# Second attention: the order of work inside one tile step, engine by engine

**Profiler page.** One profiled execution on the slowest core, in us unless ns is written; L12 is line 12 of the kernel. 1 busy time (PEld: TensorE's weight loads), 2 busy tenths in 40 slices (PEclk: granted clock), 3 DMA queues, 4 the chain that ended last, 5 costly groups with the idle time before them and its releaser, 6 DMA issues. The chain is left out here.

```text
span 1668.3 us, 37746 instructions
## 1 busy us (share of the span) xinstructions
PE 1513.7 (91%) x13904; PEld 1216.0 (73%) x13912; DVE 905.4 (54%) x3195; ACT 729.8 (44%) x1975; POOL 300.3 (18%) x383
## 2 busy tenths in 40 slices
PE   6899999999999999999599999948898989888987
PEld 5568888888888888888365656527677777766776
DVE  5336545454545454545322222226778787767786
ACT  2322222222222222222232232338788888878885
POOL 2011201111010101010440000002333233223333
PEclk9999999999999999999799999968999999999999
DMA  4009400000000000000243232248889998888996
GB/s 119 0 7 86 105 9 8 8 6 7 3 9 3 9 2 10 0 13 1 88 118 114 76 114 76 83 119 230 251 251 259 257 265 258 237 257 232 262 257 200
DMA packets 214008, 183.80 MB, mean 110 GB/s; under 512 B 83275, under 2 KB 203749, under 8 KB 211420
## 3 DMA queue, kind: packets, MB, share of 16 engines
q1 hardware_dynamic: 208494, 169.54, 39.0%
q0 software_dynamic: 5376, 12.44, 2.6%
HBM read 103.63 MB, written 78.14 MB: 109 GB/s over the span
## 5 line engine op out<-in xcount | busy, mean ns | idle before, releaser
L1564 ACT ACTIVATE a1Pm<-a1Pm,a1nmx 128x256 f32<-128x256 f32 x512 | 255.6, 504 | 0.0
L1626 DVE CUSTOM_DVE_ANT_0 a1Pm<-a1ps_S,a1Sb 128x256 f32<-128x256 f32 x512 | 195.9, 420 | 77.6 <-issue 61.2
L775 DVE TENSOR_TENSOR a0AT<-a0ps_AM,mask 128x384 f32<-128x384 f32 x256 | 124.9, 549 | 192.0 <-PE a0ps_AM L595 191.8
L780 DVE TENSOR_TENSOR a0MT<-a0ps_AM,mask 128x384 f32<-128x384 f32 x256 | 138.3, 554 | 87.4 <-PE a0ps_AM L616 86.8
L1559 ACT ACTIVATE a1Rt<-a1ps_R 128x384 f32<-128x384 f32 x264 | 127.9, 485 | 111.1 <-PE a1ps_R L1424 78.3
L1443 PE MATMUL a1ps_T<-ident,a1Pm 128*128 128x128 f32 x1024 | 158.9, 278 | 0.3 <-ACT a1Pm L1564 0.3
L1169 DVE TENSOR_TENSOR f1hid<-f1ge,f1ps_b 128x512 f32<-128x512 f32 x80 | 55.0, 687 | 192.0 <-PE f1ps_b L1102 184.4
L614 PE MATMUL a0ps_AM<-a0AT 128*128 128x256 f32 x512 | 152.9, 380 | 0.0
L1424 PE MATMUL a1ps_R<-rel_st,a1stk 72*128 72x192 bf16 x528 | 91.7, 257 | 65.0 <-ACT a1Rt L1559 49.2
L579 PE MATMUL a0ps_qk<-xnT_all,a0w_in 128*128 (+1 forms) x512 | 138.3, 393 | 2.0 <-PEq L151 1.3
L722 ACT ACTIVATE a0qk<-a0ps_qk 128x512 f32<-128x512 f32 x128 | 76.4, 597 | 116.5 <-PE a0ps_qk L579 116.5
(11 more groups left out here) (249 smaller groups left out, 2988.9 us busy)
## 6 DMA issues: line engine op xcount, KB each, us to landing
skew<-a1Rt SPq DMA_DIRECT2D x132, 384.0 KB, 5.0
a1Sb<-skew SPq DMA_DIRECT2D x131, 384.0 KB, 5.6
a1stk<-parts_q SPq DMA_DIRECT2D x51, 192.0 KB
a1stk<-parts_k SPq DMA_DIRECT2D x51, 192.0 KB
f1w<-in_L_ffn_w_kernel SPq DMA_DIRECT2D x16, 344.0 KB, 2.9
f1w<-in_L_ffn_w_kernel SPq DMA_DIRECT2D x16, 320.0 KB, 3.2
f1wo<-in_L_ffn_wo_kernel SPq DMA_DIRECT2D x16, 320.0 KB, 4.2
slots<-zeros SPq DMA_DIRECT2D x8, 512.0 KB, 15.0
```

The costliest lines, as they stand in the source:

```text
L775: nc.vector.tensor_tensor(AT[i][h][:, :], ps_AM[i][h][:, 0:HB], mask[:, :], ALU.mult).then_inc(A_ready, 1)
L780: nc.vector.tensor_tensor(MT[i][h][:, :], ps_AM[i][h][:, 0:HB], mask[:, :], ALU.mult).then_inc(M_ready, 1)
L1564: nc.scalar.activation(Pm[:, place(h), :], Pm[:, place(h), :], ACT.Exp, bias=nmx[it][:, h:h + 1], scale=-1.0, accum_out=den[it][:, h:h + 1 ...
L1626: nc.vector.tensor_tensor_reduce(out=Pm[:, place(h), :], in0=ps_S[hp % 2][:, n, :], in1=bias_of(it, hp, n), scale=-1.0, scalar=3.0e38, op0 ...
```

**Old kernel.**

- time, median of 3 runs (lowest to highest): 1667.84 us (1659.12 to 1680.68)
- profiled execution: its time, its span: 1669.93 us, 1668.3 us
- mean granted TensorE clock: 0.972
- busy in the span: PE, DVE, ACT, POOL: 91%, 54%, 44%, 18%
- busy in 1300 to 1400 us: PE, DVE, ACT, DMA share: 91.28, 79.92, 85.29 us, 0.92
- busy in 1400 to 1500 us: PE, DVE, ACT, DMA share: 86.55, 74.21, 79.47 us, 0.89
- starts of the copy of x for a batch (L1722), one per two steps: 1334.21, 1367.21, 1399.14, 1434.10 us

**Task.**

```python
dist = jnp.clip(idx[None, :] - idx[:, None], -R, R) + R      # R = 64
pe_k = rel_emb_k[dist]
pe_v = rel_emb_v[dist]
score = jnp.einsum('bhqd,bhkd->bhqk', q, k) + jnp.einsum('bhqd,qkd->bhqk', q, pe_k)
attn = jax.nn.softmax(score, axis=-1)
ctx = jnp.einsum('bhqk,bhkd->bhqd', attn, v) + jnp.einsum('bhqk,qkd->bhqd', attn, pe_v)
x = x + ctx @ W_out + b_out + ffn
```

**Change tried.** Each engine's step is written out as one list of calls instead of a loop over pairs of heads with conditions. The calls are the same; their order changes on TensorE, ScalarE and VectorE. On the issuing engine one wait is added: queries of the next batch are loaded only after the key scores of the step before.

```diff
@@ TensorE
-                    for hp in range(HP):
-                        key_scores(s, it, par, hp)
-                        rel_scores(s + 1, nit, npar, hp)
-                        if hp >= LAG:
-                            transposes(s, hp - LAG)
-                        elif behind >= 1:
-                            transposes(s - 1, hp + HP - LAG)
-                        if it == 1 and hp == 1:
-                            project_qk(r * 2 + par + 2)
-                        if behind >= 2 and hp == 1:
-                            project_out(s - 2)
-                        if behind >= 1:
-                            if hp == 2:
-                                reciprocals(s - 1)
-                            if hp in (3, 5):
-                                rel_values(s - 1, prev_b, pit, hp - 3)
-                                rel_values(s - 1, prev_b, pit, hp - 2)
-                            if hp == 4:
-                                for q in range(QUAD):
-                                    weigh(s - 1, prev_b, pit, q)
-                            if hp == 7:
-                                folds(s - 1)
-                        if it == 0 and hp == 7:
-                            project_v(r * 2 + par)
+                    key_scores(s, it, par, 0)
+                    rel_scores(s + 1, nit, npar, 0)
+                    if behind >= 1:
+                        transposes(s - 1, 6)
+                    key_scores(s, it, par, 1)
+                    if behind >= 1:
+                        transposes(s - 1, 7)
+                    rel_scores(s + 1, nit, npar, 1)
+                    if it == 1:
+                        project_qk(b + 2)
+                    key_scores(s, it, par, 2)
+                    rel_scores(s + 1, nit, npar, 2)
+                    if behind >= 2:
+                        project_out(s - 2)
+                    if behind >= 1:
+                        rel_values(s - 1, prev_b, 1 - it, 0)
+                        rel_values(s - 1, prev_b, 1 - it, 1)
+                    transposes(s, 0)
+                    rel_scores(s + 1, nit, npar, 3)
+                    key_scores(s, it, par, 3)
+                    transposes(s, 1)
+                    if behind >= 1:
+                        reciprocals(s - 1)
+                        rel_values(s - 1, prev_b, 1 - it, 2)
+                        rel_values(s - 1, prev_b, 1 - it, 3)
+                    key_scores(s, it, par, 4)
+                    key_scores(s, it, par, 5)
+                    rel_scores(s + 1, nit, npar, 4)
+                    transposes(s, 2)
+                    transposes(s, 3)
+                    rel_scores(s + 1, nit, npar, 5)
+                    if behind >= 1:
+                        for q in range(QUAD):
+                            weigh(s - 1, prev_b, 1 - it, q)
+                    rel_scores(s + 1, nit, npar, 6)
+                    key_scores(s, it, par, 6)
+                    transposes(s, 4)
+                    transposes(s, 5)
+                    rel_scores(s + 1, nit, npar, 7)
+                    key_scores(s, it, par, 7)
+                    if it == 0:
+                        project_v(b)
+                    if behind >= 1:
+                        folds(s - 1)
@@ ScalarE
-                    for hp in range(HP):
-                        keep_R(s + 1, hp)
-                        exponentials(s, it, hp)
-                        if hp % 2 == 0:
-                            if hp >= LAG:
-                                keep_T(s, it, hp - LAG)
-                            elif behind >= 1:
-                                keep_T(s - 1, 1 - it, hp + HP - LAG)
-                        if behind >= 1 and hp == 2:
-                            keep_rdT(s - 1)
-                        if it == 1 and hp == 1:
-                            keep_qk(nc, act, front, ps_p, bias_q, bias_k, r * 2 + par + 2)
+                    keep_R(s + 1, 0)
+                    if behind >= 1:
+                        keep_T(s - 1, 1 - it, 6)
+                    keep_R(s + 1, 1)
+                    exponentials(s, it, 0)
+                    if it == 1:
+                        keep_qk(nc, act, front, ps_p, bias_q, bias_k, b + 2)
+                    exponentials(s, it, 1)
+                    keep_R(s + 1, 2)
+                    keep_R(s + 1, 3)
+                    exponentials(s, it, 2)
+                    if behind >= 1:
+                        keep_rdT(s - 1)
+                    keep_T(s, it, 0)
+                    exponentials(s, it, 3)
+                    keep_R(s + 1, 4)
+                    keep_T(s, it, 2)
+                    keep_R(s + 1, 5)
+                    exponentials(s, it, 4)
+                    exponentials(s, it, 5)
+                    keep_R(s + 1, 6)
+                    keep_T(s, it, 4)
+                    keep_R(s + 1, 7)
+                    exponentials(s, it, 6)
+                    exponentials(s, it, 7)
@@ VectorE
-                    for hp in range(HP):
-                        add_scores(r, i, hp)
-                        if hp == 0:
-                            if behind >= 2:
-                                divide(s - 2)
-                            if it == 1:
-                                keep_v(r * 2 + par)
...
-                        if hp == 7 and behind >= 2:
-                            combine(s - 2)
+                    if behind >= 2:
+                        divide(s - 2)
+                    if it == 1:
+                        keep_v(b)
+                    add_scores(r, i, 0)
+                    if behind >= 1:
+                        keep_T(s - 1, 1 - it, 7)
+                        invert(s - 1, 1 - it)
+                    add_scores(r, i, 1)
+                    if behind >= 1:
+                        pick_diagonal(s - 1, 1 - it, 0)
+                    add_scores(r, i, 2)
+                    if behind >= 2:
+                        add_y(s - 2)
+                    if behind >= 1:
+                        pick_diagonal(s - 1, 1 - it, 1)
+                    add_scores(r, i, 3)
+                    keep_T(s, it, 1)
+                    if behind >= 1:
+                        pick_diagonal(s - 1, 1 - it, 2)
+                    if behind >= 2:
+                        combine(s - 2)
+                    add_scores(r, i, 4)
+                    add_scores(r, i, 5)
+                    if behind >= 1:
+                        pick_diagonal(s - 1, 1 - it, 3)
+                    keep_T(s, it, 3)
+                    add_scores(r, i, 6)
+                    keep_T(s, it, 5)
+                    add_scores(r, i, 7)
@@ SyncE
                     if it == 0:
+                        if s > 0:
+                            sp.wait_ge(sm["S_done"], s * HP)
                         stack_queries(sp, front, parts, r * 2 + par + 1, 1 - par)
```

More of the change, by code:

```diff
@@ L1502, in step @@
                     nit, npar = tile_of(i + 1)
-                    pit = 1 - it
+                    b = r * 2 + par
+                    prev_b = b - (1 if it == 0 else 0)
                     behind = tiles_behind(r, i)
-                    prev_b = r * 2 + par - (1 if it == 0 else 0)
-                    for hp in range(HP):
-                        if it == 0 and hp == 0:
-                            pe.wait_ge(keys_in[par], (r + 1) * KSTACK)
-                        key_scores(s, it, par, hp)
-                        if it == 1 and hp == 0:
-                            pe.wait_ge(queries_in[npar], (r + 1 + (1 if i == 3 else 0)) * QSTACK)
-                        rel_scores(s + 1, nit, npar, hp)
-                        if hp >= LAG:
-                            transposes(s, hp - LAG)
-                        elif behind >= 1:
-                            transposes(s - 1, hp + HP - LAG)
-                        if it == 1 and hp == 1:
-                            project_qk(r * 2 + par + 2)
-                        if behind >= 2 and hp == 1:
-                            project_out(s - 2)
-                        if behind >= 1:
-                            if hp == 2:
-                                reciprocals(s - 1)
-                            if hp in (3, 5):
-                                rel_values(s - 1, prev_b, pit, hp - 3)
-                                rel_values(s - 1, prev_b, pit, hp - 2)
-                            if hp == 4:
-                                for q in range(QUAD):
-                                    weigh(s - 1, prev_b, pit, q)
-                            if hp == 7:
-                                folds(s - 1)
-                        if it == 0 and hp == 7:
-                            project_v(r * 2 + par)
@@ new lines, in step @@
+                    if it == 0:
+                        pe.wait_ge(keys_in[par], (r + 1) * KSTACK)
+                    key_scores(s, it, par, 0)
+                    if it == 1:
+                        pe.wait_ge(queries_in[npar], (r + 1 + (1 if i == 3 else 0)) * QSTACK)
+                    rel_scores(s + 1, nit, npar, 0)
```

(1 more changed line is left out.)

**Forecast.** No engine alone filled the second attention; handshakes and a DMA loop of relative scores were taken to set its 16.5 us step. Saving 0.65 us a step over 32 steps, about 21 us, gave 1668 - 21 = 1647 us, range 1622 to 1674.

**Effect.** The edit saved 1.1% of the run time.

| | before | after |
|---|---|---|
| median (lowest to highest) | 1669.64 us (1659.12 to 1680.68) | 1654.01 us (1648.02 to 1656.21) |
| ratio after / before | | 0.9891, 95% interval 0.9853 to 0.9930 |
| profiled span | 1668.3 us | 1646.3 us |
| one step, from the starts of the copy of x | 16.70 us | 15.98 us |
| granted TensorE clock, 1200 to 1600 us | 0.99 | 1.00 |

The change makes the kernel 1.1% faster. The step time is the distance between the fourth and the sixteenth copy of x, divided by 24 steps: (1603.02 - 1202.20) / 24 and (1578.14 - 1194.52) / 24. The difference, 0.72 us, times 32 steps is 23 us, and the profiled spans differ by 22 us: the whole difference lies in this stage. The profiled execution of the changed kernel was the fastest of its four, so the profiles differ by more than the medians, which stand 16 us apart.

The account below looks back on a forecast made before the run.

Parts of the forecast that it names:

- long blocks now run beside exponentials, 0.7 us a step: Second attention: PE's relative-value and weighing blocks run during ScalarE's exponentials, cutting its 48.4 us product wait perhaps a third.
- two to four exponentials lie beside every long block: Second attention: ScalarE was said to have two to four exponentials left while PE's relative values and weighing run.
- the DMA loop shortens by about 0.9 us: Second attention: a pair's relative-score evictions come closer together, shortening the loop of scores out, back and overwritten by 0.9 us.
- The loop of 7.48 and 6.62 us: Relative scores out 7.48 us, back 6.62 us, plus 2.35 us between evictions, taken to make the 16.5 us step.
- both can't be had in full, since the DMA queues have only 10% left: Second attention: both savings are limited by nearly full DMA queues and latencies growing with load; 0.65 us a step taken.
- The sum: Second attention: 0.65 us a step saved, times 32 steps, about 21 us, from 1668 to 1647 us.
- The danger that was named, a stall on gathered rows: Combining moved mid-step could stall VectorE 1.5 us every second step; reaching score sums, it adds 24 us, giving 1690 us.

**Why the prediction was right, and where it was not.**

**The main cause.** ScalarE and TensorE each work through a list in order, and the relative scores of the eight pairs of heads pass one after the other through one PSUM buffer, from which ScalarE copies them. Each step also has three blocks of TensorE of about 2 us, two of relative values and the weighing. Where TensorE has such a block ahead of the next relative-score product, ScalarE must have as much work listed ahead of the copy of that product, or it stands, and what it stands for comes late to TensorE. The change lists two pairs of exponentials instead of one beside the weighing and beside the second block of relative values, with their key scores formed in time: what ScalarE stood behind these two fell from 42.1 to 3.6 us in 400 us. Beside the first block it lists none, and there it rose from 3.3 to 16.6 us. ScalarE's wait for these products fell from 2.02 to 0.86 us a step, which is 1.16 us, and the step from 16.70 to 15.98 us; over 32 steps that is the gain of 22 us between the profiled runs and of 16 us between the medians, 1669.64 and 1654.01 us. It is shown by a run and not only read: with the skew traffic (relative scores written to DRAM and read back skewed) halved, swapping one copy of relative scores with one pair of exponentials, so that a single pair lies beside the weighing, took the changed kernel from 1620.0 to 1653.7 us and the wait from 0.85 to 1.95 us a step. That swap was not run with full traffic. The Trainium skill, in "PSUM — Partial Sum Buffer", section "Engine vs sequencer instructions", states that ScalarE's queue is strictly first in, first out; by that rule the swap must cost something, and the trace agrees, with 0.68 us of standing at the copy while exponentials were listed behind it.

**The step "long blocks now run beside exponentials, 0.7 us a step".** Right in kind and too small: the wait fell by 1.16 us, 57%, not by a third. The estimate took a third of the whole wait without asking where it sat. By the timeline 42.1 of 48.4 us sat at two copies of eight, behind the weighing and the second block of relative values, and those are the places that the new list covers. That two to four exponentials lie beside every long block was read wrongly: beside the first one the copy of pair 3 follows that of pair 2 directly, and 16.6 of the 21.6 us that are left stand there.

**The step "the DMA loop shortens by about 0.9 us".** Wrong as a source of gain. ScalarE waited 0.84 us a step for the read-back before and 1.02 us after. With the copies of two pairs pulled apart again in the changed kernel, so that each send started later, this wait grew by only 0.12 us a step and the time stayed, 1654.7 us. With half the skew traffic, where that loop caused almost no wait, the new order still gained 19 us (1638.9 to 1620.0 us). The loop of 7.48 and 6.62 us seen in the chain was one slow instance; the medians to landing, 5.0 and 5.5 us, with the 2.35 us from the start of one copy to the end of the next, leave it some 4 us of slack in a step of 16.7 us, and ScalarE waited for the read-back only 14 times in 400 us. A bound should be tried with the median before it is put on every step.

**The step "both can't be had in full, since the DMA queues have only 10% left".** Transfers do cost, but about the same in both orders: halving them gave 34.6 us before (1673.5 to 1638.9 us) and 34.0 us after (1654.0 to 1620.0 us). They took little of the gain back: the step gained 0.72 us with full traffic and 0.83 us with half, which over 32 steps is 3.5 us and lies within the uncertainty. Of the 1.16 us by which the wait for products fell, 0.72 us reached the step. The differences by rows: 0.18 us more waiting for transfers and 0.2 us more of ScalarE's own busy time per step. Its instructions did not get longer, for their durations add up to 18.0 us a step before and 18.1 us after; they overlapped less.

**The sum.** 0.65 us a step was forecast and 0.72 us came, 21 us against 22 us in the profiles and 16 us in the medians. That is partly luck: one term was too small and another did not exist.

**The danger that was named, a stall on gathered rows.** Not seen: combining moved to the middle of the step, but with it the next gather could start earlier (GpSimd's wait for combining fell from 72.4 to 2.8 us in 400 us), the rows landed in 4.5 us (median; 5.8 before), and no wait for them is listed in the changed kernel.

**The parts of the change.** Putting TensorE's long blocks alone where the change has them, with ScalarE's order untouched, made the kernel slower, 1685.8 against 1673.5 us. Putting key scores ahead of relative scores again for three pairs in the changed kernel gave 1657.4 us against 1654.0 us, within the uncertainty. What carries the gain is that the lists of both engines fit each other. How much of it each block has is known from the timeline alone and not from a run. VectorE's new order was not run by itself. One wait that it removes, 7.8 us in 400 us that TensorE stood for VectorE's copy of the values before it projected queries and keys, seems to give nothing: in the step looked at, near 1240 us of the kernel before, ScalarE worked on without a gap, and TensorE's product of pair 3 started at 1241.85 us, as soon as the copy of pair 2 had ended.

**What to carry to other kernels.**

When two engines in order hand a single buffer back and forth, lay the long block of the one beside at least as much listed work of the other, and change both lists together; one list alone can lose. Find the places in the timeline: of a wait that is 2 us a step on average, nearly nine tenths sat at two copies of eight. Look also for the block that the new lists uncover. A chain through slow instances of a transfer does not make that loop the pace: halve the traffic and see whether the difference between two orders stays.

**What the hardware showed besides.**

Combining gathered rows on VectorE took 348 ns (median; 340 to 355) in the kernel before and 671 ns (341 to 1084) after, though the operation is the same. In every second step it now falls beside GpSimd's conversions of query and key parts, which it never did before. The changed kernel, timeline:

```profile
1395.58 1.16 POOL L1261 TENSOR_TENSOR a1low<-a1low,a1prt 128x512 f32<-128x512 f32 x1
1396.22 1.79 DVE L1691 SCALAR_TENSOR_TENSOR x_all<-a1rows,gates,x_all 128x128 f32<-128x128 f32 x2
1396.82 1.04 POOL L1255 TENSOR_TENSOR a1prt<-a1low,one 128x512 bf16<-128x512 f32 x1
...
1411.22 0.73 DVE L1691 SCALAR_TENSOR_TENSOR x_all<-a1rows,gates,x_all 128x128 f32<-128x128 f32 x2
```

Two of them take 1.79 us beside GpSimd's work and 0.73 us when GpSimd is idle, as in every step of the kernel before. The Trainium skill, "GPSIMD Engine Reference", section "1. Specifications", states that GpSimd's SBUF interfaces are shared with VectorE and contended by VectorE instructions with two SBUF inputs; this operation has two, and the trace agrees. VectorE was not what the step waited for, so no run tried what it costs.
